# Values product of a windowed attention: half the keys per matmul on four square tiles of the array

### Which function is being tuned?

```python
def local_attention(q, k, v):
    b, h, n, d = q.shape          # 4, 16, 512, 64
    w = WINDOW                    # 32
    nw = n // w
    bq = q.reshape(b, h, nw, w, d)
    ...
    bk2, bv2 = (look(bk), look(bv))   # each window's keys: the window before, and its own (64)
    ...
    sim = jnp.einsum('bhwie,bhwje->bhwij', bq, bk2) * QK_SCALE
    sim = jnp.where(mask, -jnp.finfo(sim.dtype).max, sim)
    attn = jax.nn.softmax(sim, -1)
    out = jnp.einsum('bhwij,bhwje->bhwie', attn, bv2)
    return out.reshape(b, h, n, d)
```

### Which lines change?

`probsT` loses its zero blocks and holds the transposed probabilities as they come: one eviction of 128x512 for each half `j`, in place of two of 64x512. A values matmul contracts 64 partitions instead of 128: for each half `j`, pair of heads `m`, key layout `w`, half of the partitions `a` and head of the pair `e` there is one matmul of 64 keys x 64 features against 32 queries. Partition half `a` selects the bank of `turn_ps`, where before `j` did. So each of the two evictions of heads takes all 8 pairs for half of the queries, and both wait for nearly the whole product; the product itself waits for both evictions of probabilities before its first matmul.

```diff
-        probsT = sb("probsT", [P, 2, 4, 2, P])
+        probsT = sb("probsT", [P, 2, 4, P])
...
                 act.wait_ge(p_turn, 2 * g + j + 1)
-                for a in range(2):
-                    rows = slice(DH * a, DH * a + DH)
-                    ins = act.activation(probsT[rows, j, :, :, a * DH:(a + 1) * DH],
-                                         turn_ps[rows, j, :].rearrange("p (g b q) -> p g b q", g=4, b=2), ACT.Copy)
-                ins.then_inc(p_out, 1)
-
-            def take_heads(g, t, j):
-
-                act.wait_ge(pv_done, 2 * g + j + 1)
-                act.activation(oT[:, 4 * j:4 * j + 4, t * P:(t + 1) * P], turn_ps[:, j, :].rearrange("p (g q) -> p g q", g=4),
+                act.activation(probsT[:, j].rearrange("p g q -> p (g q)"), turn_ps[:, j, :], ACT.Copy).then_inc(p_out, 1)
+
+            def take_heads(g, t, a):
+
+                act.wait_ge(pv_done, 2 * g + a + 1)
+                act.activation(oT[:, :, t * P + DH * a:t * P + DH * a + DH], turn_ps[:, a, :].rearrange("p (g q) -> p g q", g=PAIRS),
                                ACT.Copy).then_inc(o_out, 1)
...
-            def values(g, it, t, j):
-
-                if j == 0:
-
-                    pe.wait_ge(v_moved[t], 16 * (it + 1) * v_moves(t))
-                pe.wait_ge(p_out, 2 * g + j + 1)
-                for m in range(4):
-                    tokens = turn_ps[:, j, m * P:(m + 1) * P].rearrange("p (a b i) -> p b a i", a=2, b=2)
-                    for b in range(2):
-                        v = v_even if b else v_odd
-                        for e in range(2):
-                            features = slice(DH * e, DH * e + DH)
-                            at = (4 * j + m) * P + DH * e
-                            ins = pe.matmul(tokens[features, b], v[:, t, at:at + DH],
-                                            probsT[:, j, m, b, :].rearrange("p (a e i) -> p e a i", a=2, e=2)[:, e], start=True, stop=True)
-                ins.then_inc(pv_done, 1)
+            def values(g, it, t):
+
+                pe.wait_ge(v_moved[t], 16 * (it + 1) * v_moves(t))
+                pe.wait_ge(p_out, 2 * g + 2)
+                for j in range(2):
+                    for m in range(4):
+                        for w in range(2):
+                            v = v_even if w else v_odd
+                            for a in range(2):
+                                keys = slice(DH * a, DH * a + DH)
+                                for e in range(2):
+                                    features = slice(DH * e, DH * e + DH)
+                                    at = (4 * j + m) * P + DH * e
+                                    done = pe.matmul(turn_ps[features, a, ((4 * j + m) * 2 + w) * WIN:((4 * j + m) * 2 + w + 1) * WIN],
+                                                     v[keys, t, at:at + DH], probsT[keys, j, m, (2 * w + e) * WIN:(2 * w + e + 1) * WIN],
+                                                     start=True, stop=True)
+                                if j == 1 and m == 3 and w == 1:
+                                    done.then_inc(pv_done, 1)
```

More of the change, by code:

```diff
@@ L1709, in sequence @@
                     if before:
-                        values(g - 1, it + (s - 1) // NT, (s - 1) % NT, 0)
-                        values(g - 1, it + (s - 1) // NT, (s - 1) % NT, 1)
+                        values(g - 1, it + (s - 1) // NT, (s - 1) % NT)
                     if not (last and s >= NT - 3):
@@ L1766, in _ @@
                 turn_probs(g, g, j)
-            for j in range(2):
-                values(g, LAST, NT - 1, j)
+            values(g, LAST, NT - 1)
             for t in range(NT):
```

### What does the profiler show before the change?

How to read it: one execution, slowest core, us unless ns; L and a number is a source line. 1 busy time by engine, 2 the same in 40 slices (tenths; PEclk the granted TensorE clock), 3 DMA queues, 4 the chain that set the end, 5 groups by cost and what they waited for, 6 DMA issues and landing times.

```text
span 1999.8 us, 56741 instructions
## 1 busy us (share of the span) xinstructions
PE 1836.1 (92%) x21376; PEld 1412.4 (71%) x21376; DVE 1741.4 (87%) x3113; ACT 1644.0 (82%) x3063; POOL 1078.0 (54%) x653
## 2 busy tenths in 40 slices
PE   5899886799989999999999899999999998999993
PEld 3455443577778777777787688777877886788772
DVE  5777765999989999999999899999999998999963
ACT  4676665789988998899889888998899898888970
POOL 3633212566575555665555665656555666565631
PEclk7899988999999999999999999999999999999997
DMA  2000001111211111211111111112111111111110
GB/s 81 2 2 2 12 23 45 36 36 36 65 43 47 48 38 39 67 36 49 51 36 62 43 50 40 43 39 63 32 57 45 45 52 41 49 51 32 44 36 24
DMA packets 38564, 81.99 MB, mean 41 GB/s; under 512 B 6936, under 2 KB 17472, under 8 KB 38336
## 3 DMA queue, kind: packets, MB, share of 16 engines
q1 hardware_dynamic: 38336, 78.75, 13.3%
HBM read 20.08 MB, written 2.10 MB: 11 GB/s over the span
## 4 chain that ended last, share of the span: by engine, by line
PE 48%; issue 10%; DVE 10%; ACT 10%; DMA 1%; SPq 1%; DVEq 0%; ACTq 0%; POOL 0%; POOLq 0%
PE ffn_ps L1634 8%; PE score_ps L1620 7%; PE turn_ps L1603 5%; PE turn_ps L1578 5%; PE proj_ps L1563 5%; PE proj_ps L1564 4%; PE proj_ps L1565 4%; PE ffn_ps L1661 3%; PE turn_ps L1587 3%; PE ffn_ps L1667 3%; ACT q_diag L1211 2%; DVE turned L874 2%; DVE probs L899 1%; DVE ready L889 1%; ACT L1292 1%
## 5 line engine op out<-in xcount | busy, mean ns | idle before, releaser
L563 POOL TENSOR_TENSOR unit<-unit,table 128x1024 f32<-128x1024 f32 x192 | 510.0, 2676 | 416.8 <-ACT squares L1177 254.8
L568 POOL TENSOR_TENSOR probs<-probs,rrow 128x512 f32<-128x512 f32 x192 | 365.0, 1901 | 210.0 <-DVE rrow L910 209.9
L1563 PE MATMUL proj_ps<-wqkv_hi,shift_lo 128*128 128x512 f32 x576 | 305.0, 530 | 18.0 <-ACT unit L1170 11.5
L889 DVE TENSOR_TENSOR ready<-turned,rnorm 128x1024 f32<-128x1024 f32 x192 | 249.4, 1318 | 38.5 <-PE turn_ps L1578 34.0
L1578 PE MATMUL turn_ps<-ident,ready 128*128 128x128 f32 x1536 | 228.7, 277 | 48.0 <-ACT q_diag L1211 41.7
L1578 PEld LDWEIGHTS turn_ps<-ident,ready 128*128 128x128 f32 x1536 | 184.5, 143 | 105.7 <-issue 76.3
L1170 ACT ACTIVATE unit<-proj_ps 128x512 f32<-128x512 f32 x384 | 230.7, 602 | 15.2 <-PE proj_ps L1565 9.4
L1226 ACT ACTIVATE probsT<-turn_ps 64x512 f32<-64x512 f32 x384 | 227.4, 592 | 12.7 <-PE turn_ps L1587 8.1
L880 DVE TENSOR_TENSOR turned<-turned,unit 128x1024 f32<-128x1024 f32 x192 | 233.3, 1216 | 2.1 <-POOL unit L563 2.1
L839 DVE TENSOR_REDUCE ssq_pair<-squares 128x16 f32<-128x1024 f32 x192 | 231.7, 1207 | 2.6 <-ACT squares L1177 2.6
L1620 PEld LDWEIGHTS score_ps<-kT,q_diag 128*64 128x64 f32 x6144 | 195.4, 138 | 52.8 <-issue 52.8
(11 more groups left out here) (148 smaller groups left out, 3947.0 us busy)
## 6 DMA issues: line engine op xcount, KB each, us to landing
v_odd<-v_even SPq DMA_DIRECT2D x96, 384.0 KB, 3.5
v_odd<-v_even SPq DMA_DIRECT2D x72, 128.0 KB, 3.4
xcur<-XB SPq DMA_DIRECT2D x23, 256.0 KB, 3.6
gelu<-in_wqkv SPq DMA_DIRECT2D x14, 256.0 KB, 3.3
wo_s<-in_wo SPq DMA_DIRECT2D x6, 512.0 KB, 3.7
gelu<-in_wqkv SPq DMA_DIRECT2D x6, 512.0 KB, 3.8
mid<-mid SPq DMA_DIRECT2D x24, 112.0 KB, 2.1
w_s<-in_w SPq DMA_DIRECT2D x6, 384.0 KB, 3.9
```

Of the source, the lines that this page charges most:

```text
L563: pool.tensor_tensor(qk_rows(s, j), qk_rows(s, j), heads(row, H), ALU.mult).then_inc(own_out, 1)
L568: pool.tensor_tensor(probs[:, j], probs[:, j], each(rrow[:, j], 2 * WIN), ALU.mult).then_inc(probs_out, 1)
L889: dve.tensor_tensor(ready[:, j], turned[:, j], each(rnorm[:, s % 2, j * H:(j + 1) * H], DH), ALU.mult).then_inc(rotary_out, 1)
L1563: pe.matmul(there, shift_lo[:, tile], high, start=True, stop=False)
```

### How fast was the old version?

| what | before |
| --- | --- |
| time, median of 3 (lowest to highest) | 1999.15 us (1996.63 to 2002.39) |
| profiled execution: own time / span | 2001.61 us / 1999.8 us |
| busy TensorE / VectorE / ScalarE / GpSimd | 92% / 87% / 82% / 54% |
| values product, line 1603, matmul records | 6144, half with `v_odd` and half with `v_even` |
| eviction of probabilities, line 1226 | 384 of 592 ns, 64x512 each, 227.4 us busy |
| eviction of heads, line 1233 | 2 in a stage, 128x512 each |

### What happened to the run time?

| what | before | after |
| --- | --- | --- |
| time, median of 4 (lowest to highest) | 1998.04 us (1996.63 to 2002.39) | 2033.76 us (2031.27 to 2039.83) |
| profiled execution: own time / span | 2001.61 / 1999.8 us | 2036.16 / 2034.3 us |
| busy TensorE / VectorE / ScalarE | 92% / 87% / 82% | 92% / 85% / 75% |
| values product, matmul records | 6144 | 12288 |

The account below looks back on a forecast made before the run. The prediction took TensorE to set the pace: 1999 us plus 77 for the values product, minus 20 for ScalarE's relief, with a little for lost overlap, gave 2070 us, range 1970 to 2165 (slower 0.67, faster 0.26, same 0.07).

Parts of the forecast that it names:

- TensorE sets the pace: Between 1000 and 1300 us TensorE is busy 290.67 of 300 us, so extra TensorE time passes almost whole into the end.
- The product becomes 0.8 us longer in each stage, 77 us in all: Values product: 128 records would take 2.8 us a stage, plus 0.8 us, 77 us over 96 stages.
- 22 ns a record: Values product: the middle taken between 15 ns with loads fully overlapped and 31 ns unchanged, as neighbours share key rows by turns.
- a fixed cost of each record: Values product: something per record, probably its weight load, holds short records near 30 ns although they alternate tiles.
- The forecast's own comparison: First part's attention product on four column tiles streams 4.1 columns per ns, twice the 2.0 of the values product.
- save moving columns: Values product: dropping the zero half of each contraction saves moving columns but doubles the matmuls; no time given for this alone.
- the strongest way to the other side: Values product: all four quadrants load and multiply at once, 15 ns a record, ScalarE's relief leaves 1975 us; faster given 0.26.
- The later first eviction of heads lies inside time that ScalarE has won: ScalarE, local attention stages: evicting the first half of the heads later is covered by saved ScalarE time; no cost of its own.
- ScalarE's relief is worth 20 us: ScalarE loses two of four probability evictions a stage, about 1.2 us; perhaps 20 of TensorE's 41.6 us q_diag wait comes back.

### Why was the prediction right in its direction and wrong in its reason?

The main cause of the loss: the change lets the first half of the heads leave `turn_ps` only at the end of the whole values product, and ScalarE, which works through its list in order, stands still there. The old product with nothing but this later release already took 2024.92 us against 2002.45, 22 of the 36 us. The product itself, on which the forecast rested, grew by 4.6 us in all.

**TensorE sets the pace: held.** It is busy 289.27 of 300 us after the change, 290.67 before. With the two key halves of the product run one after the other, the product took 158 us more in the whole program and the kernel 165 us more.

**The product becomes 0.8 us longer in each stage, 77 us in all: wrong, and the step that failed.** The forecast took 22 ns a record, the middle between 15 ns (all four square tiles at once) and 31 ns (what a record of the old product took). Measured were 15.6 ns: 128 records in 2.00 us, against 64 in 2.02 us before. The mistake was to read 31 ns as a fixed cost of each record, from which two column tiles side by side gain nothing. They do gain: the old product's records start in pairs, 6 to 7 ns apart, a pair each 58 ns. (That a pair is two tiles is inferred: float32 matmuls on the whole array start one record each 112 ns, never two together.) The forecast's own comparison had said so: 4.1 columns per ns on four column tiles and 2.0 on the values product's two is the same rate per tile. After the change four records start together, again each 58 ns. With the two key halves run one after the other it is two again, and the product took 3.65 us, 28.5 ns a record, and the kernel 2201.10 us (one execution). A fixed cost shows only in the new records: a tile takes one each 58 ns, whether it has 64 moving columns, where the rate of the whole array (112 ns for 128 columns) gives nearly that, or 32, where it would give half. What holds the short ones is not shown. Doubling the records cost almost nothing because the tiles doubled too. Nor did the change save moving columns, as the forecast said: 64 records of 64 and 128 of 32 are the same sum. The Trainium skill, page "TensorE: Matmul & The Clock Gate", section "Part 3: Packing small matmuls — row/col tiling", says that a weight load is pulled ahead over matmuls in flight where the row groups differ, and so tiles overlap; the trace agrees that tiles on different rows overlap, by 15.6 against 28.5 ns a record. What the prediction called the strongest way to the other side, four tiles at once, is what the product did; the time was slower all the same.

**The later first eviction of heads lies inside time that ScalarE has won: wrong, and the main cause of the loss.** Before, each bank of `turn_ps` held half of the heads, and the first was complete halfway through the product; now a bank holds half of the queries, and the first is complete only near the end. ScalarE stood 2.73 us at that eviction in the stage looked at (1.10 us before), 137.8 us in all against 51.4, and then brought what follows in its list (the seed of a root, the second exponential of the softmax and the second eviction of heads) about 0.9 us late, so the next transposes waited. Two kinds of runs show it. The old product with the later release alone lost 22 us, in the same two of the four stages as the change. And the changed kernel with that eviction moved behind the exponential in these two stages took 2012.31 us, where the kernel before took 1999.98: 0.5% lost in place of 1.8%. Moved in all four stages it took 2077.53 us, since in the other two stages the operations that then stand ahead of it wait for VectorE. So the loss sits in ScalarE's order, stage by stage.

**Left out of the sum: the product now waits for both evictions of probabilities.** Added to the old product beside the late release, this wait took the kernel from 1.2% to 2.05% above the kernel before (2024.92 and 2041.68 us).

**ScalarE's relief is worth 20 us: about right in size, wrong in place.** With the evictions split again the changed kernel took 2049.60 us, so they are worth 12 to 16 us. The wait for q_diag, where the prediction looked for it, fell only from 41.6 to 38.1 us; the time came back mostly at the wait for the probabilities that the change had itself made longer. In the third of the four stages the product starts, summed over the 24 rounds, 23.6 us after the matmul record ahead of it in the kernel before, 33.9 us in the changed kernel with split evictions and 26.0 us with single ones.

So 77 us for the product should have been about 5, and two lost overlaps of together 2% stood against a relief of 0.6%. That the time moved the way that was forecast is luck: a cost that hardly existed stood in for costs that the forecast had put at nothing or left out. It is not settled why the product with the new layout is a little dearer than the old one with the same waits (2049.60 against 2041.68 us, on two chips): the intervals overlap, and no run takes it apart.

### What carries over to other kernels?

When two halves of a job are merged so that they finish together, price the release of the first half: look who waits for it, what stands behind that wait in the same engine's list, and who waits for that. An engine that is 82% busy can still hold up the one that is 96% busy, and work taken off it is worth little while its list stands at a wait. Here 128 small matmul records cost as much as 64 larger ones, because neighbours in the loop lay on all four tiles of the array; with the same records on two tiles at a time they cost 1.8 times as much. So order such a loop that neighbours go to different tiles, and price it by the records that one tile gets.

### What did the runs show that was not expected?

The product's records cost a time per tile: one each 58 ns on a tile, for 128 rows and 64 moving columns on two tiles (31 ns a record over the whole product), for 64 rows and 32 columns on two tiles (28.5 ns) and on four (15.6 ns). In the change the outputs of the two key halves lay in different banks of `turn_ps`; the Trainium skill, page "TensorEngine Tiling (Array Packing)", section "Gotcha 1: PSUM Pressure", says that row tiles cannot use one bank at the same time, and no run here shows that. And a wait of 0.3 us on TensorE, some 19 us in all at three places, was nearly invisible as idle time (4.7 us), because the ends of matmul records are modelled; it was found by the starts.
